# T series and panels of the back-transform formed in the eigenvector block, expert layer written out with overlapping batches

**Trace summary.** How to read it: one execution, slowest core, us unless ns; L and a number is a source line. 1 busy time by engine, 2 the same in 40 slices (tenths; PEclk the granted TensorE clock), 3 DMA queues, 4 the chain that set the end, 5 groups by cost and what they waited for, 6 DMA issues and landing times. The chain is left out here.

```text
span 5210.8 us, 80153 instructions
## 1 busy us (share of the span) xinstructions
PE 3578.1 (69%) x20140; PEld 1789.6 (34%) x20140; DVE 3750.3 (72%) x17170; ACT 2492.6 (48%) x9436; POOL 1432.6 (27%) x4913
## 2 busy tenths in 40 slices
PE   7999998989888888878778242222300017999998
PEld 4454554445443333333334010111100013444444
DVE  6787777777777777777776898888888855444444
ACT  4566566666666666666665546666400001121121
POOL 0777777777777773000000000000000000000000
PEclk9899899898989999999996676666655558999999
DMA  0000000000000000000000000000000010000000
GB/s 9 2 2 2 2 2 1 1 1 1 2 1 1 1 1 1 1 1 1 1 1 1 0 0 0 0 0 0 0 0 0 0 52 0 1 6 6 6 6 8
DMA packets 17646, 16.50 MB, mean 3 GB/s; under 512 B 1880, under 2 KB 14560, under 8 KB 17248
## 3 DMA queue, kind: packets, MB, share of 16 engines
q1 hardware_dynamic: 17248, 12.02, 0.8%
HBM read 7.83 MB, written 4.19 MB: 2 GB/s over the span
## 5 line engine op out<-in xcount | busy, mean ns | idle before, releaser
L282 PE MATMUL h_trailing<-h_zeros 128*128 128x512 bf16 x4118 | 1180.7, 401 | 0.0
L282 PEld LDWEIGHTS h_trailing<-h_zeros 128*128 128x128 bf16 x4118 | 434.0, 127 | 206.9 <-issue 37.5
L847 PE MATMUL ev_pairs<-ev_sgn,ev_ident_bf 128*128 128x480 bf16 x256 | 124.6, 487 | 539.4 <-ACT ev_sgn L814 539.4
L327 PE MATMUL h_prow<-A,h_vp 128*32 128x256 f32 (+1 forms) x4336 | 459.0, 390 | 33.3 <-DVE A L499 11.0
L1575 PE MATMUL ffn_pE<-fWd,ffn_hT 128*128 128x512 f32 x1024 | 478.9, 628 | 0.0
L350 PE MATMUL h_dve_bank<-h_sel,h_rows 128*128 128x1 f32 x2552 | 394.9, 252 | 4.6 <-ACT h_rows L402 4.6
L697 POOL TENSOR_TENSOR leaf_qi<-leaf_q,leaf_minus 1x2 f32<-1x2 f32 x540 | 375.6, 696 | 42.3
L350 PEld LDWEIGHTS h_dve_bank<-h_sel,h_rows 128*128 128x128 f32 x2552 | 359.1, 198 | 24.1 <-issue 10.4
L880 DVE SCALAR_TENSOR_TENSOR ev_H<-ev_H,ev_ne2s,ev_t 128x120 f32<-128x120 f32 x992 | 340.9, 344 | 35.4
L1242 PE MATMUL bt_big<-ident,YT 128*128 128x128 f32 x16 | 3.4, 401 | 500.1 <-PEq L1663 500.1
L402 ACT COPY h_rows<-h_prow 128x256 f32<-128x256 f32 (+3 forms) x766 | 252.3, 329 | 174.2 <-PE h_prow L327 171.8
(11 more groups left out here) (496 smaller groups left out, 8004.6 us busy)
## 6 DMA issues: line engine op xcount, KB each, us to landing
out_y<-X SPq DMA_DIRECT2D x16, 256.0 KB, 2.3
fWd<-in_L_ffn_Wd SPq DMA_DIRECT2D x8, 256.0 KB
A<-in_adj SPq DMA_DIRECT2D x1, 1024.0 KB, 5.4
fW<-in_L_ffn_W SPq DMA_DIRECT2D x1, 256.0 KB
gW<-in_L_gnn_W SPq DMA_DIRECT2D x2, 64.0 KB
X<-in_x SPq DMA_DIRECT2D x4, 0.5 KB, 9.7
gb<-in_L_gnn_b SPq DMA_DIRECT2D x1, 64.0 KB
gb<-in_L_gnn_b SPq DMA_DIRECT2D x1, 0.5 KB
```

The source lines that it names most:

```text
L282: nc.tensor.matmul(spare[:, 0:n], zeros[:, 0:P], zeros[:, 0:n], start=True, stop=True)
L327: last = mm(prow[32 * i:32 * i + 32, part, lo:hi], x[:, w0 + i, :], A[:, w0 + i, lo:hi], start=True, stop=True)
```

**Timings so far.**

- time, median of 3 runs (range): 5184.22 us (5177.36 to 5208.06)
- profiled execution: its own time / its span: 5212.6 us / 5210.8 us
- TensorE busy (matmul): 3578.1 us, 69%
- VectorE busy: 3750.3 us, 72%
- ScalarE busy: 2492.6 us, 48%
- GpSimd busy: 1432.6 us, 27%
- chain that ended last: PE 12%, ACT 1%; its largest line is the experts' matmul (L1575) with 9%

**Task.**

```python
# graph layer, on layernorm(x); A is the adjacency matrix
deg = jnp.sum(A, axis=0) + jnp.sum(A, axis=1) - jnp.diagonal(A)
d_inv_sqrt = jnp.where(deg > 0, jax.lax.rsqrt(deg), 0.0)
L_norm = d_inv_sqrt[:, None] * (jnp.diag(deg) - A) * d_inv_sqrt[None, :]
_, U = jnp.linalg.eigh(L_norm)
agg = jnp.einsum('mn,bnd->bmd', U.T, features)
h = jax.nn.relu(agg @ W1 + b1)
x = x + jnp.einsum('nm,bmd->bnd', U, h @ W2 + b2)
# expert layer, on xf = layernorm(x)
H = jax.nn.gelu(xf @ W1 + b1, approximate=False)
probs = jax.nn.softmax(H @ Wg + bg, axis=-1)
assign = jnp.argmax(probs, axis=-1)
for e in range(8):
    y = H @ Wd[e] + bd[e]
    out = out + jnp.where((assign == e)[:, None], probs[:, e:e + 1] * y, 0.0)
x = x + out
```

**Patch.** In `eigenvectors`, TensorE, ScalarE and GpSimd now form what depends on the reflections alone: the root of tau as one column per panel (`G.rt`), the transposed reflections, the Gram matrices, the series T, and the product W of T and the transposed, scaled panel (`G.wy`). Products of T with T plus itself are added up in PSUM with an identity matmul. `back_transform` keeps the transposes of Y and, for each panel, Z = V^T Y (scaled by `G.rt`), W Z, and the subtraction, with a semaphore count for each chunk. The expert layer's loops are written out in Python; `hT` has two buffers, and TensorE's stream has the next batch's transposes and hidden products between the experts' products of chunks 2 and 3, and the gate's products between those of chunk 0. VectorE computes the next batch's centring and variance ahead of the routing, and its scaling after it.

Removed lines that stand in the kernel above, declarations and unchanged parts are cut.

```diff
--- before.py
+++ after.py
@@ -1020,6 +1020,25 @@
...
+        W = G.wy
...
+        gram, VT = W[:, :, 0:P], G.A
...
+        V = G.V
         @block.tensor
         def _(pe):
+            pe.wait_ge(tau_in, 1)
+            for b in range(NC):
+                last = nc.tensor.matmul(pa[:, 0, b:b + 1], G.tau_b[0:1, b * P:(b + 1) * P], G.ones[0:1, 0:1],
+                                        start=True, stop=True)
+            last.then_inc(tau_col, 1)
             pe.wait_ge(pick_s, 1)
             nc.tensor.matmul(lmax[:], G.ones[:], pick[:], start=True, stop=True).then_inc(max_s, 1)
+            for b in range(NC):
+                for c in range(b, NC):
+                    last = nc.tensor.transpose(big[:, b, c * P:(c + 1) * P], V[:, c, b * P:(b + 1) * P], G.ident[:])
+            last.then_inc(vt_s, 1)
+            for b in range(NC):
+                for c in range(b, NC):
+                    vb = V[:, c, b * P:(b + 1) * P]
+                    last = nc.tensor.matmul(pb[:, b, :], vb, vb, start=(c == b), stop=(c == NC - 1))
+            last.then_inc(gram_s, 1)
+            pe.wait_ge(rows_s, NC)
+            for b in range(NC):
+                last = nc.tensor.transpose(pc[:, b, :], gram[:, b, :], G.ident[:])
+            last.then_inc(gram_t_s, 1)
+            pe.wait_ge(split_s, 1)
+            for b in range(NC):
+                nc.tensor.matmul(pb[:, b, :], PT[:, b, :], Pw[:, b, :], start=True, stop=True)
+                last = nc.tensor.matmul(pc[:, b, :], Pw[:, b, :], PT[:, b, :], start=True, stop=True)
+            last.then_inc(power_s, 1)
+            for lv in range(levels):
+                pe.wait_ge(power_copied_s, lv + 1)
+                for b in range(NC):
+                    nc.tensor.matmul(pa[:, b, :], PT[:, b, :], TT[:, b, :], start=True, stop=False)
+                    last = nc.tensor.matmul(pa[:, b, :], G.ident[:], TT[:, b, :], start=False, stop=True)
+                    if lv < levels - 1:
+                        nc.tensor.matmul(pb[:, b, :], PT[:, b, :], Pw[:, b, :], start=True, stop=True)
+                        last = nc.tensor.matmul(pc[:, b, :], Pw[:, b, :], PT[:, b, :], start=True, stop=True)
+                last.then_inc(power_s, 1)
+            pe.wait_ge(power_copied_s, levels + 1)
+            for b in range(NC):
+                last = nc.tensor.transpose(pb[:, b, :], TT[:, b, :], G.ident[:])
+            last.then_inc(turned_s, 1)
+            pe.wait_ge(turned_copied_s, 1)
+            for b in range(NC):
+                last = nc.tensor.matmul(big[:, b, b * P:N], Pw[:, b, :], VT[:, b, b * P:N], start=True, stop=True)
+            last.then_inc(w_s, 1)
         @block.scalar
         def _(act):
+            act.wait_ge(tau_col, 1)
+            nc.scalar.copy(rt[:, 0, :], pa[:, 0, 0:NC]).then_inc(tau_root, 1)
+            act.wait_ge(tau_root, 1)
+            nc.scalar.activation(rt[:, 1, :], rt[:, 0, :], ACT.Sqrt).then_inc(tau_root, 1)
+            act.wait_ge(tau_newton, 1)
+            act.wait_ge(vt_s, 1)
+            for b in range(NC):
+                nc.scalar.activation(VT[:, b, b * P:N], big[:, b, b * P:N], ACT.Copy,
+                                     scale=G.rt[:, b:b + 1]).then_inc(vt_copied_s, 1)
+            act.wait_ge(gram_s, 1)
+            for b in range(NC):
+                nc.scalar.activation(gram[:, b, :], pb[:, b, :], ACT.Copy, scale=G.rt[:, b:b + 1]).then_inc(rows_s, 1)
+            act.wait_ge(gram_t_s, 1)
+            for b in range(NC):
+                nc.scalar.activation(gram[:, b, :], pc[:, b, :], ACT.Copy, scale=G.rt[:, b:b + 1]).then_inc(square_s, 1)
+            for lv in range(levels + 1):
+                act.wait_ge(power_s, lv + 1)
+                if lv:
+                    last = nc.scalar.copy(TT[:], pa[:])
+                if lv < levels:
+                    nc.scalar.copy(Pw[:], pb[:])
+                    last = nc.scalar.copy(PT[:], pc[:])
+                last.then_inc(power_copied_s, 1)
+            act.wait_ge(turned_s, 1)
+            nc.scalar.copy(Pw[:], pb[:]).then_inc(turned_copied_s, 1)
+            act.wait_ge(w_s, 1)
+            for b in range(NC):
+                nc.scalar.copy(W[:, b, b * P:N], big[:, b, b * P:N]).then_inc(w_copied_s, 1)
+            act.wait_ge(w_copied_s, NC)
             act.wait_ge(total_s, 1)
             nc.scalar.activation(inv, total, ACT.Sqrt).then_inc(root_s, 1)
+        @block.gpsimd
+        def _(pool):
+            g = nc.gpsimd
+            g.tensor_scalar(upper[:], G.colnum[:, 0:P], G.rownum[:, 0:1], None, ALU.is_gt).then_inc(masks_s, 1)
+            g.tensor_scalar(lower[:], G.colnum[:, 0:P], G.rownum[:, 0:1], None, ALU.is_lt).then_inc(masks_s, 1)
+            pool.wait_ge(masks_s, 2)
+            pool.wait_ge(square_s, NC)
+            for b in range(NC):
+                g.tensor_tensor(PT[:, b, :], gram[:, b, :], upper[:], ALU.mult).then_inc(masks_s, 1)
+                g.tensor_tensor(Pw[:, b, :], gram[:, b, :], lower[:], ALU.mult).then_inc(masks_s, 1)
+            pool.wait_ge(masks_s, 2 + 2 * NC)
+            for b in range(NC):
+                g.tensor_tensor(TT[:, b, :], G.ident[:], Pw[:, b, :], ALU.subtract).then_inc(masks_s, 1)
+            pool.wait_ge(masks_s, 2 + 3 * NC)
+            pool.sem_inc(split_s, 1)
         @block.vector
         def _(dve):
             o = Order(dve, order_s)
+            o.then(v.memset(G.tau_b[:, N - 1:N], 1.0))
+            dve.sem_inc(tau_in, 1)
...
+            dve.wait_ge(tau_root, 2)
+            o.then(v.reciprocal(rt[:, 2, :], rt[:, 1, :]))
+            o.then(v.tensor_tensor(rt[:, 2, :], rt[:, 2, :], rt[:, 0, :], ALU.mult))
+            o.then(v.tensor_tensor(rt[:, 2, :], rt[:, 2, :], rt[:, 1, :], ALU.add))
+            o.then(v.tensor_scalar(G.rt[:], rt[:, 2, :], 0.5, None, ALU.mult))
+            dve.sem_inc(tau_newton, 1)
...
@@ -1206,138 +1320,65 @@
 def back_transform(nc, G):
...
+        v, V, Y, W = nc.vector, G.V, G.U, G.wy
...
+        pz = M.ps("pz", [P, N])
...
         @block.tensor
         def _(pe):
+            for c in range(NC - 1, -1, -1):
+                for g in range(NC):
+                    last = nc.tensor.transpose(big[:, c, g * P:(g + 1) * P], G.YT[:, g, c * P:(c + 1) * P], G.ident[:])
+                last.then_inc(turned_s, 1)
+            for i, b in enumerate(range(NC - 1, -1, -1)):
+                for c in range(NC - 1, b - 1, -1):
+                    pe.wait_ge(y_s, y_after(i, c))
+                    last = nc.tensor.matmul(pz[:], V[:, c, b * P:(b + 1) * P], Y[:, c, :], start=(c == NC - 1),
+                                            stop=(c == b))
+                last.then_inc(z_s, 1)
+                pe.wait_ge(z_copied_s, i + 1)
+                for c in range(NC - 1, b - 1, -1):
+                    nc.tensor.matmul(big[:, c, :], W[:, b, c * P:(c + 1) * P], Z[:], start=True,
+                                     stop=True).then_inc(sum_s, 1)
+            pe.wait_ge(y_s, y_after(NC, 0))
             for c in range(NC):
...
+            last.then_inc(turned_s, 1)
         @block.vector
         def _(dve):
...
+            for c in range(NC - 1, -1, -1):
+                dve.wait_ge(turned_s, NC - c)
+                v.tensor_copy(Y[:, c, :], big[:, c, :]).then_inc(y_s, 1)
+            n = 0
+            for i, b in enumerate(range(NC - 1, -1, -1)):
+                dve.wait_ge(z_s, i + 1)
+                v.tensor_scalar(Z[:], pz[:], G.rt[:, b:b + 1], None, ALU.mult).then_inc(z_copied_s, 1)
+                for c in range(NC - 1, b - 1, -1):
+                    n += 1
+                    dve.wait_ge(sum_s, n)
+                    dve.wait_ge(y_s, y_after(i, c))
+                    v.tensor_tensor(Y[:, c, :], Y[:, c, :], big[:, c, :], ALU.subtract).then_inc(y_s, 1)
+            dve.wait_ge(turned_s, NC + 1)
...
+def y_after(i, c):
+    if i == 0 or c < NC - i:
+        return NC - c
+    return NC + sum(range(1, i)) + NC - c
...
@@ -1509,6 +1550,8 @@
...
-        hT = M.sb("hT", [P, JH, N])
+        hT = M.sb("hT", [P, 2, JH, N])
...
         @block.tensor
...
-            with pe.Fori(0, B) as t:
+            def transposes(t):
...
                 last.then_inc(S["xT_ready"], 1)
...
+            def hidden(t, j):
+                if j == 0:
+                    pe.wait_ge(S["xT_copied"], t + 1)
+                if t * JH + j > 1:
+                    pe.wait_ge(S["h_copied"], t * JH + j - 1)
+                nc.tensor.matmul(pH[:, j % 2, :], G.fW1[:, j * P:(j + 1) * P], xT[:], start=True,
+                                 stop=True).then_inc(S["h_ready"], 1)
+            def experts(t, c, h):
+                if h == 0 and t * NC + c > 1:
+                    pe.wait_ge(S["y_taken"], t * NC + c - 1)
                 for j in range(JH):
+                    last = nc.tensor.matmul(pE[:, c % 2, h, :], hT[:, t % 2, j, c * P:(c + 1) * P],
+                                            G.fWd[:, j, h * N:(h + 1) * N], start=(j == 0), stop=(j == JH - 1))
+                if h == 1:
```

(204 more changed lines are left out.)

**Predicted.** Two stretches in series on the path were to shrink: the back-transform, and the expert layer, bound by TensorE. 5184 - 70 (back-transform) - 69 (expert layer) = 5045 us, range 5018 to 5085.

**Effect.** The edit saved 2.4% of the run time.

The changed kernel takes 5065.37 us (median of 4 runs, 5060.63 to 5092.86) beside 5196.14 us (5177.36 to 5217.68) for the kernel before: ratio 0.9761, 95% interval 0.9723 to 0.9799. That is 124 us less by the ratio (0.0239 x 5196), with 104 to 144 us as its interval. The forecast was 5045 us, and 139 us less than before.

What follows compares the result with a forecast made beforehand.

Steps and rivals of the forecast that it cites:

- The series would leave the path: Back-transform: about 62 us between the transposes and the panels moves beside VectorE's eigenvector chain; 4 us of transposes stay behind.
- The panels would take 32 us in place of 44.5: Back-transform panels: without the extra product and its copy, and with subtractions beside matmuls, 32 us instead of 44.5.
- The back-transform's part: Eigenvector block and back-transform: moving the series and shortening the panels together give about 70 us less.
- The gaps in which TensorE waits would be filled: Expert layer: overlapping batches removes the 2.1 us of TensorE gaps in a batch of 43.00 us.
- Three quarters of the clock's falls would go: Expert layer: gate matmuls lying between dense ones save three quarters of 2.9 us a batch.
- The price of the falls: Expert layer: the 6.1 us at clock 0.52 in a batch would be 2.9 us shorter at full clock.
- The strongest way to a slower kernel: Expert layer: written-out instruction streams stall over 5 us beyond the gain per batch, giving 5258 us; slower had chance 0.02.
- The forecast's own alternative: Expert layer: if the clock still falls in each batch, the layer gives only 34 us, time about 5080 us.

**Why the prediction was right, and where it was wrong.**

The main cause of the measured outcome is that the T series of the back-transform went beside a VectorE chain that had left TensorE idle for 500 us. With the same series held back until that chain had ended, the eigenvector block took 558.9 us in place of 503.4: 55.5 of the 79.0 us by which the back-transform's block became shorter (113.5 to 34.5) are given back. With this part of the change alone the kernel took 5127.74 us, ratio to before 0.9821 (0.976 to 0.9881), and its stages were 78 us shorter. The second cause is the overlap of batches in the expert layer, 45.7 us (686.1 to 640.4).

- **The series would leave the path (58 us once the transposes that stay are taken off, for 1 us of added VectorE work).** Right. VectorE's chain in the eigenvector block lasted 477.0 us before and 479.9 after. With the series held back it lasted 478.5: 1.5 us are added work, and 1.4 us come from what runs beside it.
- **The panels would take 32 us in place of 44.5.** Right in kind, mis-sized: 25.9 us. The 12.5 us were 8.9 for a product and a copy that go from each panel, and the rest for subtractions beside matmuls. What the forecast did not count is the clock. In the panels of before, TensorE was at half clock for longer; two products of the same form there, one at half clock and one at full:

```profile
4322.19 2.07 PE L1279 MATMUL bt_big<-bt_Z,bt_VT 128*128 128x512 f32 x2 [0.84 <-DVEq L1332]
...
4329.72 1.12 PE L1275 MATMUL bt_pb<-bt_Z,bt_TT 128*128 128x512 f32 x2 [0.84 <-DVEq L1329]
```

  Added up over such rows, and without the product that goes, half clock cost about 5.4 us in the panels of before and about 2.1 in those of the changed kernel (an estimate), so some 3 of the 6 us beyond the forecast are the clock, at which the change had not aimed. The rest is overlap: in the changed kernel the V^T Y products of the next panel start 0.1 us before the last subtraction of the one before it. The back-transform's part, forecast at 70 us, is 77 (79.0 less 2.2).
- **The gaps in which TensorE waits would be filled (2.1 us a batch, 34 in all).** Right, and rightly sized: TensorE's idle time in the stage (length less busy) fell from 47.7 to 14.4 us, 33.3 us less, and of it the waits for ScalarE from 33.8 to 1.5 us. The other 12.4 of the 45.7 us were not forecast: the busy time fell from 638.4 to 626.0 us for the same 1920 matmuls, at a clock that was no higher. In the rows a group of matmuls that waits for nothing starts 0.14 us before the end of the one ahead of it, which a wait rules out; that this is the whole of the 12.4 us is not shown. That it is the order and not the loss of the loops was measured: with the loops written out in the old order the stage took 684.2 us, ratio of the whole to before 1.0004 (0.9974 to 1.0034).
- **Three quarters of the clock's falls would go, since the narrow gate matmuls now lie between dense ones (2.2 us a batch, 35 in all).** This step failed: nothing came of it. The mean clock of the stage was 0.94 before and 0.93 after, and behind the gate's run the changed kernel still has 7 us at 0.57. The forecast had blamed the gaps ahead of the gate as much as the gate. The gaps are gone (TensorE was busy in 3.90 of the 3.90 us of the gate's window) and the falls stayed, so the narrow matmuls in one run are enough. Two runs show it: with the 16 gate products dealt out two by two behind the dense products of chunk 0 the stage took 612.6 us at clock 0.99, and with only 4 of the 16 done 575.6 us at 0.99, where the work left out is worth some 43 of those 64.8 us.
- **The price of the falls was too high as well.** It was read from one batch of 43.00 us with 6.1 us at clock 0.52. Most batches are shorter and lose less; first two batches of before, then two of the changed kernel:

```profile
4582.30:4625.30 43.00, 40.87 (x121) 20.34 (x121) 19.07 (x59) 8.19 (x12) 0.00 (x0) 0.92 0.02 6
4625.30:4666.60 41.30, 39.17 (x121) 19.29 (x121) 19.07 (x59) 8.16 (x12) 0.00 (x0) 0.96 0.02 6
```

```profile
4477.80:4516.10 38.30, 38.30 (x122) 19.40 (x121) 19.09 (x60) 8.19 (x11) 0.00 (x0) 0.96 0.03 7
4516.10:4556.00 39.90, 39.90 (x121) 20.28 (x120) 19.03 (x59) 8.19 (x11) 0.00 (x0) 0.91 0.02 7
```

  With the gate products dealt out all falls in the batches were gone, and TensorE's busy time fell by 33.2 us, 2.1 a batch where the forecast had counted 2.9; 27.8 us of it reached the stage, and 5.4 became waits for VectorE.
- **The strongest way to a slower kernel, streams that stall for their instructions, did not happen**: the written-out form was 1.9 us shorter in that stage.

So the time lay inside the range of 5018 to 5085 us partly by luck, since terms were off in opposite ways: the clock's 35 us did not come, and the back-transform, with the busy time of the expert layer, gave 19 us more than counted (7 and 12). The forecast's own alternative, in which the clock still falls in every batch, had the right condition; its 5080 us came out 15 high for those two terms and the runs' spread.

The page "TensorE: Matmul & The Clock Gate" of the Trainium skill (section "HAM oscillation — how this bites in real kernels") gives as its rule that TensorE should have no long idle gaps. By that rule neither kernel would lose its clock in the middle of the stage, where no wait is longer than 0.8 us, and both do. In the changed kernel half clock comes behind a stretch without any idle time, so here the measurement decides.

**What to carry to other kernels.**

Look for work that depends on early results alone and stands on the path behind a chain of another engine: placed beside it, nearly 60 us of TensorE and ScalarE work cost 2 us. When a stage is bound by TensorE, closing its gaps and keeping its clock are two separate gains, and matmuls of few columns spoil the second even without a gap; deal them out among wide ones where their result is not needed at once (27.8 us here, with no work removed). To say what caused a gain from code that was both written out and reordered, run it written out alone. And before pricing a loop by one of its rounds, look at the others: the batch read here was one of the 4 long ones in 15.

**What the hardware showed that was not expected.**

**The clock falls while TensorE is busy without a break.** In the changed kernel 32 matmuls of 8 columns in one run of 3.9 us were followed by 7 us at a mean clock of 0.57 (levels 1.2 and 2.4 GHz), with dense matmuls ahead of and behind them; with the same 32 in groups of 4 between wide ones, the 10.3 us that hold them had 1.00.

**VectorE's instructions become longer beside GpSimd's.** In the timeline of the changed kernel's eigenvector block, one instruction form with and without GpSimd at work:

```profile
3743.84 0.45 POOL L1138 TENSOR_TENSOR vec_PT<-wy,vec_upper 128x128 f32<-128x128 f32 x1
3743.85 0.47 DVE L1186 TENSOR_SCALAR vec_Q<-vec_Q,vec_low 128x4 f32<-128x4 f32 x1
3744.25 0.45 POOL L1139 TENSOR_TENSOR vec_Pw<-wy,vec_lower 128x128 f32<-128x128 f32 x1
...
3747.89 0.23 DVE L1186 TENSOR_SCALAR vec_Q<-vec_Q,vec_low 128x4 f32<-128x4 f32 x1
```

The same instruction takes 0.47 us where it starts with a GpSimd one of 0.45 us, and 0.23 us once GpSimd is through. The run with the series held back tests it, since GpSimd's products come only after the chain there. The same place in it:

```profile
3757.55 0.23 DVE L1188 TENSOR_SCALAR vec_Q<-vec_Q,vec_low 128x4 f32<-128x4 f32 x1
```

All five such instructions take 0.23 us there and in the kernel before, and in the changed kernel the four that meet GpSimd's work take 0.47. TensorE is not the cause: it is at work beside the one of 0.23 at 3747.89. With GpSimd, TensorE and ScalarE at work beside it VectorE's whole chain is 1.4 us longer (479.9 us in place of 478.5). The page "SBUF — State Buffer" of the Trainium skill (section "SBUF: two separate sides") says that GpSimd and certain instructions of VectorE (those in a two-port mode, or with two SBUF inputs) take a shared pair of ports as an exclusive lock. These rows agree with that in kind: VectorE's instruction, begun 0.01 us behind GpSimd's, ends 0.03 us behind its end.
